# A vision-transformer tower on one core: features made one block later, and the class tokens' router ahead of the hand-over to round 1

## The chip, the core and the metric

The kernel runs on one core of a Trainium2 chip. The time is that of one execution on the device in microseconds. The median of three runs of the kernel before is 548.87 us (548.74 to 549.02).

## What is computed

Input are four images x of 3 x 512 x 192 and one class token of 192 values. Everything is float32. The reference, cut to what matters:

```
# tokenizer: each value times six frequencies, sine and cosine, then one projection
xb = 2.0 * jnp.pi * xyz[..., None] * freq_bands
feat = jnp.concatenate([jnp.sin(xb), jnp.cos(xb)], axis=-1).reshape(b, n, -1)
h = jnp.einsum('bnf,of->bno', feat, W)                  # 6912 features -> 192
h = jnp.concatenate([cls_tok, h], axis=1)               # a class token in front
h = h + attn(layernorm(h))                              # linear attention with a forget gate
h = h + ffn(layernorm(h))                               # router, 8 experts top-2, shared branch
# attention: q, k, v, gates; cumulative sums over the tokens; layer norm; @ Wo
# ffn: probs = softmax(x @ router_w); gates, idx = top_k(probs, 2)
#      alpha * shared + (1 - alpha) * routed, alpha = sigmoid(x @ sg_w + sg_b)
```

The attention's cumulative sums run over the 513 tokens of an image. The class token stands first and is the same in all four, so the kernel computes it once (in two equal rows) and lets each image start from its state.

## The kernel before

The program is written by hand, engine by engine: five blocks of code (SyncE, GpSimd, ScalarE, VectorE, TensorE), each a list of calls whose order is the order in which that engine works. Engines wait for each other through semaphores (`wait_ge`), and no scheduler moves anything.

**Rounds and blocks.** The work runs in rounds. Round b (0 to 3) builds the features of image b and projects them. A round has nine blocks k = 0 to 8, written (b,k) below. Each block takes six feature planes of 128 x 512: three sines and three cosines. It passes four engines:
- GpSimd (POOL), `rounds(b, k)`, line 449: three roundings of x times a frequency. It waits until TensorE is done with the block three back, since the features lie in a ring of `SLOTS` = 3.
- VectorE (DVE), `remainders(b, k)`, line 908: three remainders. In round 0 also the absolute value (line 915), which in later rounds ScalarE takes.
- ScalarE (ACT), `sines(b, k)`: sine (line 557) and cosine (line 560), from round 1 on with an Abs (line 554) ahead.
- TensorE (PE), `project(b, k)`, line 1479: 24 matmuls, two records each in the profile. A block inside a round starts with its sines and needs the cosines half way. The first and the last block of a round (k = 0 and 8) go token tile by token tile and wait for sine and cosine both.

**Beside the blocks**, each round b does the attention and the front of the router of the tokens made in round b - 1, cut in steps `attn0` to `attn8`. In round 0 these are two copies of the class token, a = 0: tiles of 2 rows. The steps stand between the blocks on each engine: `attn5` is the norm of the attention's output, `attn6` its transposed copy with scale and bias, `attn7` the residual and the next norm, `attn8` the split of the normed rows into a high and a low part (`xh_ready`, `xl_ready`). Then `router(a)` follows: on TensorE the matmuls with the router's weights (lines 1656 to 1660), on VectorE the copy of the logits and a chain of top-2 steps (lines 1090 to 1107), on ScalarE one Exp (line 678), on VectorE `gates(a)`. In before, the router of the tokens of round b - 1 stands in round b, for the class tokens thus in round 1: on TensorE behind block (1,0) and `attn1(1)`'s transposes.

**Other steps in round 0.** `split_hi_piece(0)` and `(1)` on ScalarE (lines 698 and 699) and `split_piece(0)` and `(1)` on VectorE (lines 1213 and 1216) split the shared weights in a high and a low part. `weight_high(k)` on ScalarE (line 567) and `weight_low(k)` on GpSimd (line 460) do that to the projection's weights; `weight_low(k)` stands behind `rounds(0, k + 3)` and waits for `weight_high(k)`.

**The hand-over.** The projected tokens of a round stand in four PSUM tiles. ScalarE copies them out in `take_h(b)` (line 590), and block (b+1, 0) on TensorE waits tile by tile for these copies (`h_tile`, `h_ready`), since it overwrites the tiles. VectorE's norm of the tokens, `attn0(b + 1)`, waits for the last of them.

In round 1 the step `move_k` copies a half of K from one set of partitions to another with a DMA, ahead of `attn3(1)` on TensorE (line 1575).

After round 3 follow the shared branch (`up`, `down`), the expert tiles and the output; the change doesn't touch them.

Of the kernel before, what the change touches and what calls it, by code (L numbers as in the profile page):

```python
# [90 lines left out]
def build(nc, xT, wT, lead, cls_tok, packed, wsa, wsb, wds, wea, web, wdea, wdeb, blank, slots, ydram, out):  # L91
    with ExitStack() as ctx:
# [439 lines left out]
        def _(act):  # L532
# [215 lines left out]
            weight_high(3)  # L748
            sines(0, 6)
            weight_high(4)  # L750
            sines(0, 7)
            attn6(0)
            split_hi_piece(0)
            weight_high(5)
            sines(0, 8)
            split_hi_piece(1)
            weight_high(6)
            sines(1, 0)
            attn8(0)
            weight_high(7)  # L760
            take_h(0)

            for b in range(1, B):

                sines(b, 1)
                feature_high(b, 1)
                sines(b, 2)
                attn1(b)
                feature_high(b, 2)
                sines(b, 3)  # L770
                router(b - 1)
                odds(b)
                take_v(b, 0)
                log_odds(b)
                feature_high(b, 3)
                sines(b, 4)
                take_v(b, 1)
                powers(b)
                move_k(b)
                feature_high(b, 4)  # L780
                if b >= 2:
                    take_ranks(b - 1)
                take_k_rows(b)
                sines(b, 5)
                feature_high(b, 5)
                sines(b, 6)
                feature_high(b, 6)
                sines(b, 7)
                attn6(b)
                feature_high(b, 7)  # L790
                sines(b, 8)
                attn8(b)
                if b + 1 < B:
                    sines(b + 1, 0)
                take_h(b)
# [50 lines left out]
        def _(dve):  # L846
# [481 lines left out]
            remainders(0, 4)  # L1328
            attn2(0)
            remainders(0, 5)  # L1330
            remainders(0, 6)
            attn3(0)
            make_state()
            attn5(0)
            remainders(0, 7)
            attn6(0)
            split_piece(0)
            remainders(0, 8)
            attn7(0)
            split_piece(1)  # L1340
            remainders(1, 0)
            attn8(0)
            dve.wait_ge(split_done, SP_)
            dve.memset(spare[0:DB, 0, :], 0.0)

            for b in range(1, B):

                remainders(b, 1)
                attn0(b)
                remainders(b, 2)  # L1350
                attn1(b)
                router(b - 1)
                remainders(b, 3)
                negatives(b)
                clip_odds(b)
                gates(b - 1)
                remainders(b, 4)
                running_sum(b)
                weigh_qk(b)
# [102 lines left out]
        def _(pe):  # L1462
# [367 lines left out]
            attn8(0)  # L1830
            project(0, 8)
            pe.wait_ge(router_split, 2)

            for b in range(1, B):

                project(b, 0, range(3))
                router(b - 1, 0)
                project(b, 0, range(3, 6))
                attn1(b)
                router(b - 1, 1)  # L1840
                project(b, 1)
                attn2(b)
                project(b, 2)
                attn2b(b)
                project(b, 3)
                if b >= 2:
                    ranks(b - 1)
                attn3(b)
                project(b, 4, range(3))
                attn4(b)  # L1850
                project(b, 4, range(3, 6))
                attn5(b)
                project(b, 5)
                attn6(b)
                project(b, 6)
                attn7(b)
                project(b, 7)
                attn8(b)
                project(b, 8)
# [148 lines left out]
```

## Time and profile before

| | us |
|---|---|
| median of three runs | 548.87 |
| the profiled execution | 548.74 |
| its span in the profile | 546.9 |
| TensorE matmul busy | 532.7 (97%) |
| VectorE busy | 365.2 (67%) |
| ScalarE busy | 303.2 (55%) |
| GpSimd busy | 192.8 (35%) |
| round 0 on TensorE: first block's start to (1,0)'s start | 6.26 to 82.99 |

The span is what the hardware profiler saw, from the first to the last instruction; 1.8 us of the execution lie around it. In the timelines a row has the start in us from the span's start, the length in us, the engine, the line of the kernel, the operation, what is written and read, and how many such instructions in a row were merged; in brackets stands the idle time of the engine before it and what ended that. PE records overlap, since matmuls are pipelined.

### The profile page before, as it was taken

Reading aid. Unit: us, or ns where it says so; the run is one execution under the profiler, and the core shown is the slowest. Engines: PE = TensorE matmul, PEld = TensorE weight load, DVE = VectorE, ACT = ScalarE, POOL = GpSimd, SP = SyncE. Lnnn points to the kernel's source line nnn. Section 1 sums busy time; section 2 is a strip of 40 time slices with the busy share of each in tenths; the row PEclk is TensorE's granted clock in tenths of the full one; section 3 lists DMA queues with packets and bytes.
Section 4 is the critical chain, followed back from the end, with each engine's and each line's share of the span. In section 5 each row is a group of like instructions: output and inputs, shape, how many; then the busy total and the mean of one; then the engine's idle time right before and its main releaser. Section 6 shows DMA issues by size and latency. Waiting matters only on the chain.

```text
span 546.9 us, 9142 instructions
## 1 busy us (share of the span) xinstructions
PE 532.7 (97%) x3251; PEld 500.4 (92%) x3251; DVE 365.2 (67%) x1034; ACT 303.2 (55%) x416; POOL 192.8 (35%) x212
## 2 busy tenths in 40 slices
PE   9999999999999999999999999999998999999997
PEld 8999999899999899999989999779787899999865
DVE  8847659655777657986953984758788256666437
ACT  4495456978647884667694872463232145544410
POOL 6235436232243312855212550004402324444500
PEclk9999999999999999999999999999999999999999
DMA  8910093010100001210000010601003532431174
GB/s 329 332 41 19 20 333 128 20 23 7 40 1 20 20 1 29 77 42 1 1 1 11 30 50 1 231 11 48 31 19 121 161 123 68 151 100 52 52 219 143
DMA packets 23488, 42.49 MB, mean 78 GB/s; under 512 B 2502, under 2 KB 15044, under 8 KB 23348
## 3 DMA queue, kind: packets, MB, share of 16 engines
q1 hardware_dynamic: 19560, 33.31, 18.8%
q0 software_dynamic: 3472, 8.07, 4.2%
q10 hardware_dynamic: 412, 0.53, 0.5%
q8 instruction: 27, 0.44, 0.3%
q14 instruction: 17, 0.14, 0.1%
HBM read 31.74 MB, written 14.79 MB: 85 GB/s over the span
## 4 chain that ended last, share of the span: by engine, by line
PE 68%; DVE 21%; ACT 7%; issue 3%; another core or an unknown queue 1%; DMA 0%; ACTq 0%; DVEq 0%
PE ps L1479 27%; PE ps L1475 5%; DVE feat L908 4%; PE ps L1723 4%; PE ps L1776 2%; PE ps L1778 2%; PE ps L1477 2%; ACT feat L557 1%; ACT feat L560 1%; PE ps L1685 1%; PE ps L1754 1%; PE ps L1758 1%; PE ps L1756 1%; PE ps L1755 1%; PE ps L1757 1%
## 5 line engine op out<-in xcount | busy, mean ns | idle before, releaser
L1479 PE MATMUL ps<-w_tok,feat 128*128 128x192 f32 x1392 | 233.2, 327 | 1.6 <-ACT H L590 1.0
L1479 PEld LDWEIGHTS ps<-w_tok,feat 128*128 128x128 f32 x1392 | 226.1, 190 | 3.3 <-issue 3.3
L449 POOL TENSOR_SCALAR feat<-fx 128x512 int32<-128x512 f32 x108 | 94.9, 893 | 150.1 <-PE ps L1477 101.6
L908 DVE SCALAR_TENSOR_TENSOR feat<-fx,feat 128x512 f32<-128x512 f32 x102 | 72.9, 767 | 2.6 <-POOL feat L449 2.3
L554 ACT ACTIVATE feat<-feat 128x1536 f32<-128x1536 f32 x27 | 40.1, 1484 | 46.0 <-DVE feat L908 46.0
L557 ACT ACTIVATE feat<-feat 128x1536 f32<-128x1536 f32 x34 | 50.5, 1484 | 22.9 <-DVE feat L915 22.2
L495 POOL DMA_INDIRECT ydram<-yr,xs x39 | 37.8, 970 | 54.0 <-DVE yr L1247 54.0
L560 ACT ACTIVATE feat<-feat,half_pi 128x1536 f32<-128x1536 f32 x35 | 54.6, 1560 | 0.0
L1475 PE MATMUL ps<-w_r,X 128*128 128x384 f32 x168 | 52.0, 375 | 0.0
L692 ACT ACTIVATE s_ring<-ps 128x512 f32<-128x512 f32 x24 | 14.4, 599 | 55.2 <-PE ps L1689 45.1
L489 POOL DMA_INDIRECT slots<-pay_a,posi x17 | 17.3, 1018 | 76.7 <-DVE posi L1173 73.2
L1477 PE MATMUL ps<-w_r,f_lo 128*128 128x192 f32 x168 | 42.0, 250 | 0.0
L1723 PE MATMUL ps<-w_down,hid_ring 128*128 128x192 f32 x192 | 35.4, 328 | 2.2 <-DVE H L1205 2.2
L1723 PEld LDWEIGHTS ps<-w_down,hid_ring 128*128 128x128 f32 x192 | 31.6, 190 | 3.9 <-issue 2.9
L1477 PEld LDWEIGHTS ps<-w_r,f_lo 128*128 128x128 f32 x168 | 32.1, 191 | 0.0
L1475 PEld LDWEIGHTS ps<-w_r,X 128*128 128x128 f32 x168 | 31.6, 188 | 0.0
L1197 DVE TENSOR_TENSOR hid_ring<-s_ring,ps 128x512 f32<-128x512 f32 x24 | 16.3, 684 | 18.2 <-PE ps L1689 13.9
L896 DVE TENSOR_TENSOR f_lo<-feat,X 128x1024 fp32r<-128x1024 f32 x21 | 26.5, 1262 | 1.6 <-ACT X L577 1.6
L714 ACT ACTIVATE xhr<-ps 128x256 fp32r<-128x256 f32 x39 | 15.0, 384 | 21.4 <-PE ps L1736 21.4
L577 ACT ACTIVATE X<-feat 128x1024 fp32r<-128x1024 f32 x21 | 22.1, 1052 | 5.0 <-DVE r L989 4.2
L1240 DVE TENSOR_TENSOR hidt<-sr,ps 128x192 f32<-128x192 f32 x39 | 13.8, 354 | 16.4 <-ACT sr L720 14.4
L720 ACT ACTIVATE sr<-ps 128x192 f32<-128x192 f32 x39 | 12.9, 330 | 20.9 <-issue 13.4
(322 smaller groups left out, 991.5 us busy)
## 6 DMA issues: line engine op xcount, KB each, us to landing
slots<-in_blank SPq DMA_DIRECT2D x1, 5031.0 KB, 19.5
w_tok<-in_wT SPq DMA_DIRECT2D x7, 576.0 KB, 8.9
fx<-in_xT SPq DMA_DIRECT2D x15, 256.0 KB, 2.8
xs<-slots SPq DMA_DIRECT2D x5, 645.0 KB, 7.0
yin<-ydram SPq DMA_DIRECT2D x8, 384.0 KB, 7.1
raw_a<-in_wea SPq DMA_DIRECT2D x4, 384.0 KB, 5.5
raw_b<-in_web SPq DMA_DIRECT2D x4, 384.0 KB, 6.1
w_tok<-in_wT SPq DMA_DIRECT2D x4, 288.0 KB, 7.9
```

The source lines that it names most:

```text
L449: ins = pool.tensor_scalar(feat[:, k % SLOTS, i, :].bitcast(I32), x[:, x_block(k), :], f_col[:, fi:fi + 1], 1.0, ALU.mult, ALU.mult)
L495: pool.indirect_dma_start(ydram, bass.IndirectOffsetOnAxis(ap=idx, axis=0), yr[:, s % NYR, :], None).then_inc(yscat[s % NYR], 16)
L554: act.activation(feat[:, k % SLOTS, 3:6, :], feat[:, k % SLOTS, 0:3, :], ACT.Abs).then_inc(abs_ready, 1)
L557: act.activation(feat[:, k % SLOTS, 0:3, :], feat[:, k % SLOTS, 0:3, :], ACT.Sin, scale=TWO_PI).then_inc(sin_ready, 1)
L560: act.activation(feat[:, k % SLOTS, 3:6, :], feat[:, k % SLOTS, 3:6, :], ACT.Sin, bias=half_pi[:, :], scale=-TWO_PI).then_inc(sin_ready, 1)
L577: act.activation(f_hi[:, k % 2, :, :].rearrange("p i t -> p (i t)"), feat[:, k % SLOTS, 6 - R3:6, :].rearrange("p i t -> p (i t)"), ACT.Co ...
L896: dve.tensor_tensor(f_lo[:, k % SLOTS, 6 - R3:6, :].rearrange("p i t -> p (i t)"), feat[:, k % SLOTS, 6 - R3:6, :].rearrange("p i t -> p ( ...
L908: ins = dve.scalar_tensor_tensor(feat[:, s, i, :], x[:, x_block(k), :], f_col[:, fi:fi + 1], feat[:, s, i, :].bitcast(I32), ALU.mult, ALU. ...
L1475: pe.matmul(ps[:, TOK[t], 0:2 * D], f, w_r[:, w_at(k) + i:w_at(k) + i + R3 + 1:R3, :], start=False, stop=False, skip_group_check=True)
L1477: return pe.matmul(out_, f_lo[:, k % SLOTS, i, tokens], w_r[:, w_at(k) + i + R3, :], start=False, stop=False, skip_group_check=True)
L1479: return pe.matmul(out_, feat[:, k % SLOTS, i, tokens], w_tok[:, w_at(k) + i, :], start=(k == 0 and i == 0), stop=(k == NG - 1 and i == 5) ...
L1723: ins = pe.matmul(ps[:, DN0 + t // 2, (t % 2) * D:(t % 2 + 1) * D], hid_ring[:, q % 3, t * P:(t + 1) * P], w_down[:, c, :], start=(c == 0 ...
```

## The change

In round 0 the order of calls is changed on three engines, and for the class tokens (a = 0) the router moves from round 1 to the end of round 0. No instruction's work changes.
- VectorE: `remainders(0, 6)` moves behind `attn5(0)`; `remainders(0, 7)` behind `split_piece(0)`; `remainders(0, 8)` behind `split_piece(1)`; `remainders(1, 0)` behind `attn8(0)` and a memset. `router(0)` stands behind it, ahead of round 1, and `gates(0)` behind `attn0(1)`.
- ScalarE: `sines(0, 7)`, `(0, 8)` and `(1, 0)` move behind `split_hi_piece(0)`, `split_hi_piece(1)` and `attn8(0)`. `router(0)` stands ahead of `take_h(0)`.
- TensorE: `router(0, 0)` and `router(0, 1)` stand behind `project(0, 8)`, ahead of round 1. For two tokens the first half holds no matmul, the second one five.

```
 # ScalarE
             weight_high(4)
-            sines(0, 7)
             attn6(0)
             split_hi_piece(0)
+            sines(0, 7)
             weight_high(5)
+            split_hi_piece(1)
             sines(0, 8)
-            split_hi_piece(1)
             weight_high(6)
+            attn8(0)
             sines(1, 0)
-            attn8(0)
             weight_high(7)
+            router(0)
             take_h(0)
...
                 sines(b, 3)
-                router(b - 1)
+                if b >= 2:
+                    router(b - 1)
...
 # VectorE
             remainders(0, 5)
-            remainders(0, 6)
             attn3(0)
             make_state()
             attn5(0)
-            remainders(0, 7)
+            remainders(0, 6)
             attn6(0)
             split_piece(0)
-            remainders(0, 8)
+            remainders(0, 7)
             attn7(0)
             split_piece(1)
-            remainders(1, 0)
+            remainders(0, 8)
             attn8(0)
             dve.wait_ge(split_done, SP_)
             dve.memset(spare[0:DB, 0, :], 0.0)
+            remainders(1, 0)
+            router(0)
...
                 attn0(b)
+                if b == 1:
+                    gates(0)
                 remainders(b, 2)
                 attn1(b)
-                router(b - 1)
+                if b >= 2:
+                    router(b - 1)
...
-                gates(b - 1)
+                if b >= 2:
+                    gates(b - 1)
...
 # TensorE
             project(0, 8)
             pe.wait_ge(router_split, 2)
+            router(0, 0)
+            router(0, 1)
...
                 project(b, 0, range(3))
-                router(b - 1, 0)
+                if b >= 2:
+                    router(b - 1, 0)
                 project(b, 0, range(3, 6))
                 attn1(b)
-                router(b - 1, 1)
+                if b >= 2:
+                    router(b - 1, 1)
```

The order on ScalarE from the middle of round 0 to the hand-over, before and after in one piece. Each row is a kind of instruction with its line; L557 and L560 are sine and cosine, L567 is `weight_high`, L698 and L699 are the weight split, L672 and L673 `attn8(0)`, L678 the router's Exp and the table load ahead of it, L590 the copies of the projected tokens:

```order
 L567 ACTIVATE w_r<-w_tok 128x384 [waits wt_in4]
-L557 ACTIVATE feat<-feat 128x1536 [waits r_ready]
-L560 ACTIVATE feat<-feat,half_pi 128x1536
 L656 ACTIVATE xt_a<-ps,pack 128x2 [waits xpose2]
 L698 ACTIVATE wa_hi<-raw_sa 128x768 [waits ws_in]
 L699 ACTIVATE wb<-raw_sb 128x768
+L557 ACTIVATE feat<-feat 128x1536 [waits r_ready]
+L560 ACTIVATE feat<-feat,half_pi 128x1536
 L567 ACTIVATE w_r<-w_tok 128x384 [waits wt_in5]
```

The sine and cosine of (0,7) stood ahead of the first weight split and now stand behind it. At the hand-over, the order on ScalarE of the kernel after the change:

```order
L672 ACTIVATE xc<-ps 128x2 [waits xpose3]
L673 ACTIVATE xc<-ps 128x2
L554 ACTIVATE feat<-feat 128x1536 [waits r_ready]
L557 ACTIVATE feat<-feat 128x1536 [waits abs_ready]
L560 ACTIVATE feat<-feat,half_pi 128x1536
L567 ACTIVATE w_r<-w_tok 128x384 [waits wt_in7]
L678 ACT_TABLE_LOAD
L678 ACTIVATE ez<-dz 2x2 [waits dz_ready]
L590 ACTIVATE H<-ps 128x192 [waits tok_tile,split_done]
```

In before, L554 to L560 stood ahead of L672, and no L678 stood between L567 and L590. A second table load, for the sine of (1,1), stands further on, ahead of its L557. TensorE between the last block of round 0 and the first of round 1, before the change (the line numbers here are those of the profile):

```order
L1479 MATMUL ps<-w_tok,feat 128x192 [waits sin_ready,wt_in8]
L1479 MATMUL ps<-w_tok,feat 128x192 x23
L1479 MATMUL ps<-w_tok,feat 128x192 [waits h_tile,sin_ready,router_split]
L1479 MATMUL ps<-w_tok,feat 128x192 x2
L1479 MATMUL ps<-w_tok,feat 128x192 [waits h_tile]
```

and after it (the lines are 7 higher there: L1486 is the block's matmul, L1663 to L1667 are the router's):

```order
L1486 MATMUL ps<-w_tok,feat 128x192 [waits sin_ready,wt_in8]
L1486 MATMUL ps<-w_tok,feat 128x192 x23
L1663 MATMUL ps<-wra_hi,xc 2x10 [waits xl_ready,xh_ready,router_split]
L1664 MATMUL ps<-wra_lo,xc 2x10
L1665 MATMUL ps<-wra_hi,xc 2x10
L1666 MATMUL ps<-wrb,xc 2x10
L1667 MATMUL ps<-wrb,xc 2x10
L1486 MATMUL ps<-w_tok,feat 128x192 [waits h_tile,sin_ready]
```

The five router matmuls of the class tokens now stand between the two blocks. On VectorE, where the remainders are L908, the absolute value L915 and the weight split L1213 and L1216, the order in before behind `attn5(0)` is this:

```order
L885 TENSOR_SCALAR xn_c<-ps,mv,y 2x192 [waits ln_step]
L908 SCALAR_TENSOR_TENSOR feat<-fx,feat 128x512 [waits n_ready]
L908 SCALAR_TENSOR_TENSOR feat<-fx,feat 128x512 x2
L915 TENSOR_SCALAR feat<-feat 128x1536 [waits r_raw]
L1039 TENSOR_SCALAR r<-ps,pack 64x2 [waits xpose2]
L1213 TENSOR_TENSOR wa_lo<-raw_sa,wa_hi 128x768 [waits split_hi]
L1216 TENSOR_TENSOR wb<-raw_sb,wb 64x768
```

The rows of this piece are the same ones after the change; what differs is that the remainders in it are those of (0,6) and no longer those of (0,7).

## Rows read from the trace of the kernel before

**Rows 1.** The page's engine table, its first entry: busy us, share of the span, instructions.
```profile
PE 532.7 (97%) x3251; PEld 500.4 (92%) x3251; DVE 365.2 (67%) x1034; ACT 303.2 (55%) x416; POOL 192.8 (35%) x212
```
**Rows 2.** PE's waits in the first 180 us: total us, times, longest.
```profile
PE ps L1479 <- ACT H L590: 1.0, 1, 1.0
PE ps L1575 <- DMA r<-r: 0.8, 1, 0.8
```
**Rows 3.** PE's timeline: the start, round 0's last blocks, round 1's first.
```profile
1.17 4.98 PE L1467 MATMUL ps<-pay_a 128*128 128x192 f32 x16 [1.17 <-DVE pay_a L1291]
...
57.24 7.97 PE L1479 MATMUL ps<-w_tok,feat 128*128 128x192 f32 x48
...
65.88 8.07 PE L1479 MATMUL ps<-w_tok,feat 128*128 128x192 f32 x48
...
74.00 7.97 PE L1479 MATMUL ps<-w_tok,feat 128*128 128x192 f32 x48
82.99 8.04 PE L1479 MATMUL ps<-w_tok,feat 128*128 128x192 f32 x48 [1.02 <-ACT H L590]
90.87 0.66 PE L1530 MATMUL ps<-pack,xn 128*128 128x128 f32 x4
...
91.72 0.25 PE L1656 MATMUL ps<-wra_hi,xc 128*2 128x10 f32 x1
...
91.91 0.17 PE L1660 MATMUL ps<-wrb,xc 128*2 128x10 f32 x1
```
**Rows 4.** DVE's timeline, 53 to 91 us: remainders, first weight split, norms.
```profile
53.30 2.05 DVE L908 SCALAR_TENSOR_TENSOR feat<-fx,feat 128x512 f32<-128x512 f32 x3
...
61.07 0.96 DVE L1213 TENSOR_TENSOR wa_lo<-raw_sa,wa_hi 128x768 fp32r<-128x768 f32 x1 [3.35 <-ACT wb L699]
62.04 1.66 DVE L1216 TENSOR_TENSOR wb<-raw_sb,wb 64x768 fp32r<-64x768 f32 x1
...
70.51 0.30 DVE L1062 TENSOR_SCALAR pay_a<-h_c,mv,y 2x64 f32<-2x64 f32 x1
...
74.33 3.26 DVE L908 SCALAR_TENSOR_TENSOR feat<-fx,feat 128x512 f32<-128x512 f32 x3
...
89.57 1.25 DVE L885 TENSOR_SCALAR xn<-H,mv,y 128x192 f32<-128x192 f32 x4
```
**Rows 5.** ACT's timeline, 56 to 84 us.
```profile
56.38 1.49 ACT L557 ACTIVATE feat<-feat 128x1536 f32<-128x1536 f32 x1 [6.05 <-DVE feat L915]
57.77 1.56 ACT L560 ACTIVATE feat<-feat,half_pi 128x1536 f32<-128x1536 f32 x1
59.23 0.33 ACT L656 ACTIVATE xt_a<-ps,pack 128x2 f32<-128x2 f32 x1
...
82.10 0.52 ACT L567 ACTIVATE w_r<-w_tok 128x384 fp32r<-128x384 f32 x1
82.51 0.99 ACT L590 ACTIVATE H<-ps 128x192 f32<-128x192 f32 x4
```
**Rows 6.** Groups by line of ACT, 50 to 100 us: count, busy us, mean ns.
```profile
L590 ACT ACTIVATE H<-ps 128x192 f32<-128x192 f32 x4 | 1.0, 342 | 0.0
```
**Rows 7.** Timelines of ACT and DVE: a table load, the router's first and last steps.
```profile
39.91 1.28 ACT L557 ACT_TABLE_LOAD   x1 [0.84 <-DVE r L989]
42.64 1.48 ACT L557 ACTIVATE feat<-feat 128x1536 f32<-128x1536 f32 x1 [1.44 <-DVE feat L915]
...
95.04 0.16 DVE L1090 COPY lg<-ps 2x9 f32<-2x9 f32 x1
...
97.36 0.20 DVE L1107 TENSOR_SCALAR dz<-lg,pack 2x1 f32<-2x1 f32 x1
...
105.35 0.20 ACT L678 ACTIVATE ez<-dz 2x2 f32<-2x2 f32 x1
```
**Rows 8.** POOL's timeline: the rounding that ran beside DVE's remainders at 74.33.
```profile
74.05 3.01 POOL L449 TENSOR_SCALAR feat<-fx 128x512 int32<-128x512 f32 x3 [0.56 <-PE ps L1479]
```
**Rows 9.** Busy time by stretch, columns PE, PEld, DVE, ACT, POOL, granted clock, DMA.
```profile
2.00:4.00 2.00, 2.00 (x8) 2.00 (x7) 1.57 (x11) 0.78 (x2) 0.45 (x1) 1.00 0.92 328
```

More of the change, by code:

```diff
@@ L750, in _ @@
             weight_high(4)
-            sines(0, 7)
             attn6(0)
             split_hi_piece(0)
+            sines(0, 7)
             weight_high(5)
+            split_hi_piece(1)
             sines(0, 8)
-            split_hi_piece(1)
             weight_high(6)
+            attn8(0)
             sines(1, 0)
-            attn8(0)
             weight_high(7)
+            router(0)
             take_h(0)
@@ L770, in _ @@
                 sines(b, 3)
-                router(b - 1)
+                if b >= 2:
+                    router(b - 1)
                 odds(b)
@@ L1330, in _ @@
             remainders(0, 5)
-            remainders(0, 6)
             attn3(0)
@@ L1334, in _ @@
             attn5(0)
-            remainders(0, 7)
+            remainders(0, 6)
             attn6(0)
             split_piece(0)
-            remainders(0, 8)
+            remainders(0, 7)
             attn7(0)
             split_piece(1)
-            remainders(1, 0)
+            remainders(0, 8)
             attn8(0)
@@ L1344, in _ @@
             dve.memset(spare[0:DB, 0, :], 0.0)
+            remainders(1, 0)
+            router(0)
             for b in range(1, B):
@@ L1349, in _ @@
                 attn0(b)
+                if b == 1:
+                    gates(0)
                 remainders(b, 2)
                 attn1(b)
-                router(b - 1)
+                if b >= 2:
+                    router(b - 1)
                 remainders(b, 3)
@@ L1355, in _ @@
                 clip_odds(b)
-                gates(b - 1)
+                if b >= 2:
+                    gates(b - 1)
                 remainders(b, 4)
@@ L1832, in _ @@
             pe.wait_ge(router_split, 2)
+            router(0, 0)
+            router(0, 1)
             for b in range(1, B):
                 project(b, 0, range(3))
-                router(b - 1, 0)
+                if b >= 2:
+                    router(b - 1, 0)
                 project(b, 0, range(3, 6))
                 attn1(b)
-                router(b - 1, 1)
+                if b >= 2:
+                    router(b - 1, 1)
                 project(b, 1)
```

## The prediction

> **What bounds the kernel now.** I read the page's engine table first, then the list of PE's waits, then the timelines of PE, DVE, ACT and POOL around the places that the change touches. The engine table says that PE is busy for 532.7 of 546.9 us [rows 1]: whatever makes PE wait is paid in full, and work taken off another engine gives nothing unless PE was waiting for it. Two of its waits for others lie where the change works [rows 2]: 1.0 us for ACT's copy of the projected tokens (`take_h(0)`, line 590) before block (1,0), and 0.8 us for the move of K before `attn3(1)`. So the change can win back at most about 1.8 us, and the question is which waits it makes. In the PE timeline [rows 3] the reader is to see that blocks (0,6), (0,7) and (0,8) start at 57.24, 65.88 and 74.00, each right behind small work, and that only (1,0) at 82.99 starts behind a gap. I call that last start T0.
>
> **Part 1: the remainders one place later.** In before, DVE makes the remainders of block k one PE block early: those of (0,6) ahead of `attn3(0)`, and those of (0,7) at 53.30 behind `attn5(0)`, with ACT's sine at 56.38, 0.86 us before PE has even begun (0,6) [rows 4, 5]. After the change each of (0,6), (0,7), (0,8) and (1,0) moves back by one place, so (0,6) takes the slot at 53.30 that (0,7) had. The sum, link by link:
> Block (0,6): its sine is the row at 56.38, 1.49 us long, so it ends at 57.87. From ACT's end to PE's start I take 0.14 us: the first H copy starts at 82.51, one takes 0.342 us, and PE starts at 82.99 [rows 3, 5, 6]. PE starts at 58.01 in place of 57.24: **0.77 us**.
> Block (0,7): in before, from ACT's cosine at 57.77 over `attn6(0)` and the first weight split to DVE's `split_piece(0)` at 61.07 it is 3.30 us [rows 4, 5]. Now `weight_high(4)` stands between as well, 0.41 us (82.10 to 82.51) [rows 5], so 61.48. DVE's piece takes 2.63 us (to 62.04 + 1.66) [rows 4]: 64.11. Only then come the remainders of (0,7), 3.08 us to ACT's start (53.30 to 56.38): 67.19. Sine 1.49 and 0.14 more: PE at 68.82. It could have started at 58.01 + 8.64 (57.24 to 65.88) = 66.65: **2.17 us**.
> Block (0,8): the cosine starts at 68.58 (1.39 us behind the sine, as 57.77 is behind 56.38). The way to DVE's second split is the same 3.30 us, with `weight_high(5)` (0.41) in place of `attn6(0)` (some 0.2 of the 0.33 us of its row at 59.23, which the next one overlaps): 72.09. DVE's `attn7(0)` stands ahead of the split; in before it was done at 70.81 [rows 4], and the remainders ahead of it now end within 0.1 us of where they did, so it doesn't bind. Split 2.63, remainders 3.08: ACT starts at 77.80. This block wants sine and cosine, 1.39 + 1.56: 80.75, PE at 80.89. It could have started at 68.82 + 8.12 (65.88 to 74.00) = 76.94: **3.95 us**.
> What hid all this before was the one block of lead, about 8 us; a chain of ACT split, DVE split, remainders and sine takes about 10.6 us a round (67.19 to 77.80), more than the 8.1 us that PE takes, so the waits grow. POOL isn't late: its `weight_low(4)` now waits until 59.75 (59.23 + 0.52) [rows 5], and the rounding of (0,8) is done by about 64, where it is wanted at 74.72. No DMA is moved past anything; the loads of x for round 1 go out later with the remainders, with a whole round to spare.
>
> **Part 2: the router of the two class tokens before the hand-over.** (0,8) ends at 80.89 + 7.97 = 88.86. Now PE does the router's five small matmuls behind it; they took 0.36 us from the first start at 91.72 to the last end [rows 3], and begin about 0.16 us before the end of the block ahead (block (1,0) ends at 82.99 + 8.04 = 91.03, the transposes behind it start at 90.87 [rows 3]): done at 89.06. DVE's chain of top-2 steps runs from 95.04 to 97.56 in before, 2.52 us [rows 7], and for the two releases around it I estimate 0.04 us each: ACT goes on at 91.66. ACT's `router(0)` stands ahead of `take_h(0)`, so all four H copies, the last of which lets DVE start its norm and the first of which lets PE start (1,0), wait for it. Its Exp is 0.20 us long, of which the next one overlaps 0.1 (as at 82.51), and a table load is 1.28 us [rows 5, 7]. The load I cost at nothing: the row at 39.91 is a load that ran while its sine still waited for the remainders until 42.64 [rows 7], so loads don't wait with their activation. It is covered by the 2.52 us of DVE's chain if ACT is free by 90.3; block (1,0)'s three activations start at about 84.2 (80.75, `weight_high(6)` 0.41, an estimated 1.0 for `attn8(0)` on ACT and DVE and for a memset, 2.05 of remainders) and take some 1.48 us each, then `weight_high(7)` 0.41: free at 89.1, or 90.3 if the remainders before them fall together with POOL's rounding, which cost 1.2 us once (3.26 against 2.05) [rows 4, 8]. Then Exp at 91.66, first H copy at 91.76, PE 0.48 us later as in before: **T0 = 92.24** against 82.99. The idle time at this place is 92.24 - 89.06 = 3.2 us against 1.02.
> The shift at T0 is thus 9.25 us: 0.77 + 2.17 + 3.95 of part 1, 2.2 of idle time more at the hand-over, 0.2 of router work that now stands before T0.
>
> **Part 3: what round 1 gives back or takes.** The five matmuls no longer stand in round 1: -0.2 us (91.72 to 91.91, and one short step more) [rows 3]. DVE loses 2.5 us of router behind `attn1(1)` and the few steps of `gates(0)` further on, ACT an Exp of 0.1 us but gains one load of the sine table, 1.28 us, ahead of (1,1)'s sine. The K move's wait of 0.8 us [rows 2] may shrink: between 0 and -0.77 us; I take -0.4, since ACT is what DVE waits for there and ACT gains little. Against that, `attn1(1)` on PE had no slack: DVE's normalized tokens were ready at 90.82 and PE took them at 90.87 [rows 3, 4]. DVE now starts the remainders of (1,1) 0.6 us earlier against T0, but beside POOL's rounding, which waited for `weight_low(7)`. By the nearest rows this is nothing (2.05) or 1.2 us (3.26) [rows 4, 8]: a wait of 0 to 0.6 us, I take 0.3.
> The Trainium skill (SBUF — State Buffer, Who interferes with whom) says that a DVE instruction with two SBUF inputs contends with a GpSimd instruction that reads SBUF, for the whole instruction. That agrees with the 3.26 us row, and by it the wait would be 0.6 instead of 0.3, which makes 557.9.
> Rounds 2 and 3 and all behind them are unchanged and shift as a whole.
> Sum: 9.25 - 0.2 - 0.4 + 0.3 = **+8.9 us**. The profiled run took 548.74 us (the median is 548.87, 0.13 more): **557.6 us**.
>
> **The rivals.**
> *PE's clock falls in the new gaps.* Idle times of 3.9 and 3.2 us don't exist in before, where the longest here is 1.0 us [rows 2]. What a cold PE costs is at the start: 16 matmul records of 128x192 in 4.98 us, 0.311 us each, where a block has 48 in 7.97, 0.166 each, although the granted clock is printed as 1.00 there too [rows 3, 9]. One such stretch costs 4.98 - 2.66 = 2.3 us. One fall gives 559.9, two give 562.2. For it: the pace at the start. Against: the gaps are short, and a full block of 8 us stands between each two of them. 17 in 100, of which 4 for two.
> The Trainium skill (TensorE: Matmul & The Clock Gate, HAM oscillation — how this bites in real kernels) has this as a rule: an idle gap long enough brings the clock back to half, 1.2 GHz of 2.4. The start's pace agrees with such a state; no row of before shows a fall after a gap. By that rule the time would be one of the two just given.
> *The table load waits with its Exp.* Then 1.28 us more at the hand-over: 558.9. Against it is the row at 39.91. 8 in 100.
> *Only the hand-over costs.* If the three-slot ring of features hid part 1, +2.0 us would be left: 550.8. It would need DVE or ACT to have the lead back, and both take their work strictly in the written order. 6 in 100.
> *Faster.* The gap of 1.02 us came from ACT doing the three activations of (1,0) ahead of `take_h(0)`, because their remainders ended only at 77.59 [rows 4]. If the features of (1,0) and the class-token router were both done by the end of (0,8), ACT would copy H tile by tile as PE finishes the tiles, and both waits of rows 2 would go: 548.74 - 1.8 = 546.9. It decides if PE's router could be reached before (0,8) ends; it stands behind (0,8) in PE's order, so the 3.2 us follow. 2 in 100.
>
> **How the numbers follow.** The forecast has 67 in 100, the clock 17, the load 8, the hand-over alone 6, faster 2. The range is 556.0 to 560.6: from the forecast with the K wait gone, no wait at `attn1(1)` and a tenth or two less at each of the eight hand-overs, up to one clock fall with 0.7 over it. Left out are two falls, the hand-over alone and faster, 12 in 100. About 0.2% (1.1 us) is what a measurement of this kernel can tell from no change: faster 0.02, within 0.01, slower 0.97.
>
> **What would show it.** In the profile of the changed kernel PE should wait for ACT's sine or cosine (line 557 or 560 of before) three times, growing, about 0.8, 2.2 and 3.9 us, and once some 3.2 us for an H copy, with DVE's small router steps and ACT's Exp in that gap; the table load should stand ahead of the end of DVE's chain. Matmuls behind the gaps at 0.166 us apart say that the clock stayed. The forecast is wrong if the waits before (0,7) and (0,8) stay under 1 us, or if PE's busy time grows.

## The result and the profile after

The changed kernel takes 561.4 us (560.6 to 562.1, four runs) against 548.81 us of the kernel before in the same comparison (548.6 to 549.0): slower by 12.6 us, ratio 1.0229 with a 95% interval of 1.0211 to 1.0247. The forecast was 557.6 us with a range up to 560.6. The direction was right; the size was 8.9 us and is 12.6, and the time lies above the range. The profiled execution took 560.57 us, its span is 558.7 us, 11.8 more than before; it is the shortest of the five on record, so the traces below explain 11.8 us and the median holds 0.8 more.

First the page's engine table and its clock line, in 40 slices, in tenths of full speed. It answers to [rows 1]:

```profile
PE 536.0 (96%) x3251; PEld 504.3 (90%) x3251; DVE 366.0 (66%) x1034; ACT 306.2 (55%) x418; POOL 188.1 (34%) x212
...
PEclk9999998999999999999999999999999999999999
```

PE's busy time has grown by 3.3 us although it has the same 3251 instructions. That is the sign that the forecast named as one that would refute it, and one slice of the clock line is no longer full. PE's waits in the stretch from 60 to 190 us of the kernel after, with total, number and longest, where [rows 2] had 1.0 and 0.8 us:

```profile
PE ps L1486 <- ACT H L590: 4.3, 1, 4.3
PE ps L1486 <- ACT feat L560: 4.0, 1, 4.0
PE ps L1486 <- ACT feat L557: 2.0, 1, 2.0
```

The K move's wait is gone, and three new ones stand there. PE's timeline of the kernel after, with the same blocks as [rows 3] (the lines are 7 higher):

```profile
57.21 8.04 PE L1486 MATMUL ps<-w_tok,feat 128*128 128x192 f32 x48 [0.16 <-ACT feat L557]
...
68.02 8.04 PE L1486 MATMUL ps<-w_tok,feat 128*128 128x192 f32 x48 [2.03 <-ACT feat L557]
...
80.25 9.72 PE L1486 MATMUL ps<-w_tok,feat 128*128 128x192 f32 x48 [3.97 <-ACT feat L560]
...
94.36 9.72 PE L1486 MATMUL ps<-w_tok,feat 128*128 128x192 f32 x48 [4.28 <-ACT H L590]
103.92 0.60 PE L1537 MATMUL ps<-pack,xn 128*128 128x128 f32 x4
```

(0,6) starts where it did (57.24), (0,7) 2.1 us later, (0,8) 6.25 and (1,0) 11.4 us later; `attn1(1)`'s transposes stand 13.05 us later. Two of the four blocks are 9.72 us long in place of 7.97 and 8.04 [rows 3], for the same 48 records. The busy time by stretch has the reason (columns: stretch and its length, PE, PEld, DVE, ACT and POOL with their instructions, granted clock, share and GB/s of DMA):

```profile
80.00:82.00 2.00, 1.75 (x8) 1.78 (x9) 1.29 (x4) 0.64 (x4) 1.40 (x2) 0.77 0.47 161
82.00:84.00 2.00, 2.00 (x8) 2.00 (x7) 2.00 (x3) 0.00 (x0) 2.00 (x3) 0.50 1.07 429
...
86.00:90.00 4.00, 4.00 (x30) 3.89 (x28) 0.00 (x0) 3.98 (x4) 0.66 (x1) 1.00 1.06 335
...
94.00:96.00 2.00, 1.64 (x6) 1.67 (x7) 2.00 (x5) 1.08 (x6) 0.00 (x0) 0.68 0.44 135
96.00:98.00 2.00, 2.00 (x8) 2.00 (x8) 1.83 (x12) 1.98 (x2) 0.00 (x0) 0.50 0.84 304
98.00:104.00 6.00, 6.00 (x38) 5.98 (x37) 5.59 (x24) 4.86 (x5) 0.00 (x0) 0.99 0.03 9
```

The granted clock falls to 0.50, that is the lower of its two levels, 1.2 GHz, within the first microsecond of each of the two blocks that stand behind a 4 us gap, and is full again before the block ends. In a stretch at 0.50 PE has 8 records in 2 us where it otherwise has some 12 to 15 (38 in 6 us, 30 in 4). The Trainium skill (TensorE: Matmul & The Clock Gate, HAM oscillation — how this bites in real kernels) has it that idle gaps between bursts of matmuls bring the clock down; here the trace agrees for the two gaps of 4.0 and 4.3 us, and no fall follows the gap of 2.0 us before (0,7).

The mean granted clock of each execution is on record too. It is 0.994 in the profiled one, which has the two stretches at 0.50, and in one other (560.57 and 560.63 us), and 0.991 in the other three (560.88, 561.92 and 562.10 us). Those three thus spent more time at the lower level, at a place that no trace shows.

The last piece is DVE's router chain at the hand-over, which in before took 2.52 us [rows 7]. DVE's timeline:

```profile
90.12 0.16 DVE L1092 COPY lg<-ps 2x9 f32<-2x9 f32 x1 [5.77 <-PE ps L1667]
...
90.49 0.52 DVE L1097 TENSOR_TENSOR key<-lg,top 2x8 f32<-2x8 f32 x1
91.05 0.63 DVE L1098 TENSOR_TENSOR key<-key,pack 2x8 f32<-2x8 f32 x1
91.71 0.15 DVE L1099 TENSOR_REDUCE top<-key 2x1 f32<-2x8 f32 x1
91.90 0.45 DVE L1100 TENSOR_TENSOR oh<-key,top 2x8 f32<-2x8 f32 x1
...
93.58 0.19 DVE L1109 TENSOR_SCALAR dz<-lg,pack 2x1 f32<-2x1 f32 x1
```

and what POOL and ACT do at that time:

```profile
90.31 2.03 POOL L449 TENSOR_SCALAR feat<-fx 128x512 int32<-128x512 f32 x3
```

```profile
89.27 1.28 ACT L678 ACT_TABLE_LOAD   x1
93.80 0.20 ACT L678 ACTIVATE ez<-dz 2x2 f32<-2x2 f32 x1 [3.25 <-DVE dz L1109]
```

The chain takes 3.65 us: three steps of 0.15 us have become 0.45 to 0.63 while POOL rounds (1,2). POOL's row is three instructions of 0.69 us, which end at 91.00, 91.67 and 92.34, and the three slow steps end at 91.01, 91.68 and 92.35: each ends together with the POOL instruction that it met. The reduction at 91.71 has one input and kept its 0.15 us. The table load ran from 89.27 to 90.55, and the Exp behind it waited for DVE until 93.80, so the load cost nothing, as forecast.

### The profile page after: what moved, and what is told of

Its sections match the earlier page's. It is cut to its first block, busy times and chain, and to the rows that moved or that the text cites. A ratio compares the mean times of both kernels' runs of the same rounds, so it can differ in the third digit from the quotient of the medians.

```text
span 558.7 us, 9144 instructions
## 1 busy us (share of the span) xinstructions
PE 536.0 (96%) x3251; PEld 504.3 (90%) x3251; DVE 366.0 (66%) x1034; ACT 306.2 (55%) x418; POOL 188.1 (34%) x212
## 4 chain that ended last, share of the span: by engine, by line
PE 81%; DVE 12%; ACT 4%; issue 2%; ACTq 0%; DVEq 0%
PE ps L1486 35%; PE ps L1482 5%; PE ps L1730 4%; PE ps L1484 2%; PE ps L1783 2%; PE ps L1785 2%; DVE feat L910 2%; PE ps L1692 2%; PE ps L1696 1%; PE ps L1694 1%; PE ps L1695 1%; PE ps L1693 1%; PE ps L1761 1%; PE ps L1762 1%; PE ps L1763 1%
## 5 line engine op out<-in xcount | busy, mean ns | idle before, releaser
L1486 PE MATMUL ps<-w_tok,feat 128*128 128x192 f32 x1392 | 236.6, 330 | 10.5 <-ACT H L590 4.3
L1486 PEld LDWEIGHTS ps<-w_tok,feat 128*128 128x128 f32 x1392 | 229.4, 192 | 12.5 <-issue 12.3
L449 POOL TENSOR_SCALAR feat<-fx 128x512 int32<-128x512 f32 x108 | 93.5, 881 | 152.4 <-PE ps L1484 104.6
L557 ACT ACTIVATE feat<-feat 128x1536 f32<-128x1536 f32 x34 | 50.5, 1485 | 31.4 <-DVE feat L917 30.6
L554 ACT ACTIVATE feat<-feat 128x1536 f32<-128x1536 f32 x27 | 40.0, 1483 | 41.5 <-DVE feat L910 41.5
L560 ACT ACTIVATE feat<-feat,half_pi 128x1536 f32<-128x1536 f32 x35 | 54.6, 1559 | 0.0
```

Of the source, the lines that this page charges most:

```text
L449: ins = pool.tensor_scalar(feat[:, k % SLOTS, i, :].bitcast(I32), x[:, x_block(k), :], f_col[:, fi:fi + 1], 1.0, ALU.mult, ALU.mult)
L554: act.activation(feat[:, k % SLOTS, 3:6, :], feat[:, k % SLOTS, 0:3, :], ACT.Abs).then_inc(abs_ready, 1)
L557: act.activation(feat[:, k % SLOTS, 0:3, :], feat[:, k % SLOTS, 0:3, :], ACT.Sin, scale=TWO_PI).then_inc(sin_ready, 1)
L560: act.activation(feat[:, k % SLOTS, 3:6, :], feat[:, k % SLOTS, 3:6, :], ACT.Sin, bias=half_pi[:, :], scale=-TWO_PI).then_inc(sin_ready, 1)
L1486: return pe.matmul(out_, feat[:, k % SLOTS, i, tokens], w_tok[:, w_at(k) + i, :], start=(k == 0 and i == 0), stop=(k == NG - 1 and i == 5) ...
```

## The experiments

My theory after the result: the waits are those of the forecast, the excess is the clock (two falls of 1.7 us, 9.72 against 8.04) and the router chain (1.1 us). Rivals: the long blocks have another reason, such as the DMAs that land at 82 to 86 us; the forecast's waits were right only by chance; one part of the change alone makes the loss. All times are medians of four or five runs beside runs of the kernel before on the same chip, which had medians of 548.83 to 548.95 us.

### Part 1 alone

The kernel after with the router calls back in round 1:

```
             weight_high(7)
-            router(0)
             take_h(0)
...
             remainders(1, 0)
-            router(0)
...
             pe.wait_ge(router_split, 2)
-            router(0, 0)
-            router(0, 1)
```

> Part 1 of the change alone: the remainders and sines of (0,6) to (1,0) one place later; the class tokens' router stays in round 1. Theory (waits plus two clock falls of 1.7 us each, one of them behind the 4 us wait before (0,8)): block (0,8) starts 6.25 us later than in before as it does after the change, runs 1.7 us longer because the granted clock is at 0.5 for 3.4 us, and the wait for the H copy before (1,0) shrinks from 1.0 to some 0.3 us, since ACT is done with (1,0) before (0,8) ends; no second fall. Sum +6.25 + 1.7 - 0.7, and the K move's wait of 0.8 may go: 555.3 to 556.2 us. Rival without a clock price (the slow blocks come from the router part): 553.6 to 554.4 us. Rival that the three-slot ring hides part 1: 549 to 550 us.

Measured: 554.44 us, +5.5, ratio 1.0096 (1.0079 to 1.0112). PE's waits from 60 to 190 us are two:

```profile
PE ps L1479 <- ACT feat L560: 4.0, 1, 4.0
PE ps L1479 <- ACT feat L557: 2.0, 1, 2.0
```

and (0,8) and (1,0) run together without a gap:

```profile
80.87 17.52 PE L1479 MATMUL ps<-w_tok,feat 128*128 128x192 f32 x96 [3.97 <-ACT feat L560]
```

The same two blocks take 15.77 us in one piece in the version that beats both kernels, further down, so 17.52 holds one clock loss of 1.75. The time is 0.9 us under the lower edge of what I expected. The wait for the H copy, 1.0 us in before, is zero and not 0.3, which is 0.3 of it; that the K move's wait is gone was in the lower edge already, and the other 0.6 us stay open. The waits and the fall are as the theory has them; the time lies at the upper edge of the rival without a clock price, so the time alone wouldn't decide, but the block length does.

### Part 2 alone

The kernel after with the old order of remainders and sines in round 0:

```
             remainders(0, 5)
+            remainders(0, 6)
             attn3(0)
...
             attn5(0)
-            remainders(0, 6)
+            remainders(0, 7)
             attn6(0)
             split_piece(0)
-            remainders(0, 7)
+            remainders(0, 8)
             attn7(0)
             split_piece(1)
-            remainders(0, 8)
+            remainders(1, 0)
             attn8(0)
```

> Part 2 of the change alone: the class tokens' router ahead of the hand-over, the order of round 0 as in before. Theory: (0,8) ends at 82.0, attn8(0)'s low part on DVE is ready only at 82.4, router matmuls to 82.9, DVE's chain of 2.5 to 3.5 us behind a memset, Exp and first H copy: (1,0) starts at 86.2 to 87.2 in place of 83.0, that is an idle time of 4.2 to 5.2 us, so the clock falls once (granted 0.5 for 3.4 us, +1.7 us). Round 1 gives back 0.2 us of matmuls and up to 0.8 us of the K move's wait. Sum +3.2 to 4.2, +1.7, -1.0: 552.7 to 553.7 us. Rival without a fall: 551.0 to 552.0 us. Rival in which both parts are needed for the loss: within 0.5 us of before.

Measured: 554.24 us (553.64 to 556.17), +5.3, ratio 1.0105 (1.0082 to 1.0129). One of PE's two waits, and the block behind the other:

```profile
PE ps L1663 <- DVE xc L1073: 0.9, 1, 0.9
```

```profile
87.59 9.62 PE L1486 MATMUL ps<-w_tok,feat 128*128 128x192 f32 x48 [4.65 <-ACT H L590]
```

One fall and a hand-over of 5.6 us of idle time in two pieces. The time is 0.5 us above what I expected: the router chain was slowed beside POOL here too and took 4.01 us (82.99 to 87.00), where I had allowed 2.5 to 3.5. Each part alone costs 5.3 to 5.5 us. Their sum is 10.8, and both together cost 12.6. The difference of 1.8 is what before's two waits of 1.0 and 0.8 us come to: each part alone wins them back, and together they can be won back only once. That is an argument from the sums; no run shows it by itself, and the clock's part also differs between these kernels.

### PE kept busy in the gaps

Ten extra matmuls, whose result isn't used, in each long gap:

```
+            def fill(n):
+                for _ in range(n):
+                    pe.matmul(ps[:, A0, 0:D], pay_a[1][:, NT, 0:P], pay_a[1][:, NT, 0:D], start=True, stop=True)
...
             attn8(0)
+            fill(10)
             project(0, 8)
             pe.wait_ge(router_split, 2)
             router(0, 0)
             router(0, 1)
+            fill(10)
```

> The kernel after the change with ten extra matmuls of 128x192 float32 (3.3 us at full clock) in each of the two gaps, behind attn8(0) and behind the class tokens' router; they write a PSUM bank that nothing uses there, and the result isn't used. The waits stay as long, only PE isn't idle in them. Theory (the excess over the forecast is the clock): granted clock 1.00 throughout, blocks (0,8) and (1,0) 8.0 us again in place of 9.7, 561.4 - 3.4 = 558.0 us. Rival (the two blocks are slow for another reason, such as the DMAs that land at 82 to 86 us): both stay at 9.7 us and the time at 561.4 us or above.

Measured: 558.61 us (558.19 to 559.32), 2.8 us under the kernel after, though PE does 20 matmuls more. Both blocks are short again, and behind the filler (in the first row; 20 records) is an idle time of 0.7 us:

```profile
76.20 3.42 PE L1479 MATMUL ps<-pay_a 128*128 128x192 f32 x20
80.33 8.04 PE L1491 MATMUL ps<-w_tok,feat 128*128 128x192 f32 x48 [0.72 <-ACT feat L560]
...
93.70 8.04 PE L1491 MATMUL ps<-w_tok,feat 128*128 128x192 f32 x48 [1.86 <-ACT H L590]
```

The clock is 1.00 in both stretches that had 0.50 after the change, while the same DMAs land:

```profile
80.00:84.00 4.00, 3.67 (x23) 3.70 (x24) 3.20 (x6) 0.72 (x4) 3.32 (x4) 1.00 0.93 335
...
94.00:98.00 4.00, 4.00 (x27) 4.00 (x25) 3.69 (x18) 3.05 (x4) 0.00 (x0) 1.00 0.50 171
```

So the length of the two blocks is the clock and not the DMAs. In the profiles (0,8) starts at 80.33 and 80.25: the filler delays nothing there. Two of the other runs (558.84 and 559.32 us) have a mean clock of 0.997 and 0.996, so even with the filler some runs have time at the lower level.

The time is 0.6 us above the expected 558.0, and this trace has the reason. With (0,8) short again DVE's router chain starts earlier and meets two pieces of POOL's work, first `weight_low(7)` and then the rounding of (1,2). It takes 4.58 us (88.52 to 93.10) against 3.65 in the kernel after, so 0.9 of the 3.4 us is lost again:

```profile
89.45 0.98 DVE L1100 TENSOR_TENSOR oh<-key,top 2x8 f32<-2x8 f32 x1
```

```profile
89.42 1.00 POOL L460 TENSOR_TENSOR w_r<-w_tok,w_r 128x384 fp32r<-128x384 f32 x1 [4.43 <-ACT w_r L567]
```

### Half as much filler

The same with `fill(5)` at both places.

> The kernel after the change with five extra matmuls (1.7 us) in each gap in place of ten, so that PE idles some 2.3 us behind them before (0,8) and 2.6 to 3.0 us before (1,0). Theory (what counts is the length of idle time in one piece; 2.0 us before (0,7) cost nothing in every run): the clock stays at 1.00 and the time is that of the ten-matmul kernel, 558.6 us. Rival (any gap of this size costs in some runs): between 558.6 and 562 us, spread by 1.7 us from run to run.

Measured: 560.87 us (560.14 to 562.39), not told apart from the kernel after (561.4). My theory was wrong. The rival comes nearer, but the falls come in every run and not in some: the mean clock is 0.988 to 0.994 in all four. The profiled run has both falls, although PE idled only 2.33 and 2.55 us in one piece behind the filler.

```profile
75.79 1.79 PE L1479 MATMUL ps<-pay_a 128*128 128x192 f32 x10
79.91 9.72 PE L1491 MATMUL ps<-w_tok,feat 128*128 128x192 f32 x48 [2.33 <-ACT feat L560]
```

The idle time of 2.03 us before (0,7) isn't followed by a fall in any of these traces, with full blocks on both sides. What decides between 2.03 us there and 2.33 us behind 1.8 us of filler stays open; I ran nothing that would tell it.

### POOL's rounding behind the router chain

```
                 for k in range(NG):
+                    if b == 1 and k == 2:
+                        pool.wait_ge(dz_ready, 1)
                     rounds(b, k)
```

> The kernel after the change, with POOL's rounding of (1,2) held back until DVE's router chain of the class tokens is done (a wait on its last step). In the kernel after, three of the chain's steps with two inputs from SBUF took 0.52, 0.63 and 0.45 us beside that rounding in place of 0.15, and the chain 3.65 us in place of 2.52. Theory (the two engines get in each other's way): the chain takes 2.5 us again, (1,0) starts 1.1 us earlier, the clock falls all the same (3.2 us idle, as far as seen 2.0 us isn't enough and 4.0 is; that is open): 560.3 us, or 558.6 if the shorter gap spares the second fall. Rival (the steps were slow for another reason): 561.4 us.

Measured: 559.05 us, with single runs at 557.5, 558.9, 559.3 and 561.0. The profiled one is the fastest. In it the chain's steps are short, and (1,0) starts behind a gap of 3.14 us at full clock:

```profile
89.95 0.16 DVE L1094 COPY lg<-ps 2x9 f32<-2x9 f32 x1 [5.78 <-PE ps L1669]
...
90.33 0.15 DVE L1099 TENSOR_TENSOR key<-lg,top 2x8 f32<-2x8 f32 x1
90.52 0.15 DVE L1100 TENSOR_TENSOR key<-key,pack 2x8 f32<-2x8 f32 x1
...
92.27 0.19 DVE L1111 TENSOR_SCALAR dz<-lg,pack 2x1 f32<-2x1 f32 x1
```

```profile
93.06 8.04 PE L1488 MATMUL ps<-w_tok,feat 128*128 128x192 f32 x48 [3.14 <-ACT H L592]
```

The chain takes 2.51 us (89.95 to 92.46) against 3.65: POOL's rounding was the cause of the slow steps in the kernel after. The Trainium skill (SBUF — State Buffer, Who interferes with whom) names just this pair, a DVE instruction with two SBUF inputs and a GpSimd instruction that reads SBUF; the trace agrees, with 0.15 us against 0.52 and 0.63 for the same two steps. The spread of 3.5 us from run to run, where the kernel before has 0.7, goes with the clock: the mean granted clock on record is 0.997 in the profiled run, whose only fall is that of (0,8), 0.994 in the runs of 558.9 and 559.3 us, and 0.991 in that of 561.0. Each 0.003 less goes with 1.5 to 2 us more. That the second fall stands behind the gap of some 3 us is argued, since only the profiled run has a trace.

### PE kept busy, and the rounding later

`fill(10)` and `fill(8)` in the gaps, and the wait on POOL of the last experiment.

> The kernel after the change with both findings taken out of it: PE kept busy in the two gaps (ten and eight extra matmuls of 128x192 in a bank that nothing uses there), and POOL's rounding of (1,2) behind the router's chain. Theory (forecast's waits were right, and what it lacked is 3.4 us of clock and 1.1 us of slowed router steps): 561.4 - 3.4 - 1.1 = 556.9 us, within 0.7 us of the forecast of 557.6 without a fall. Rival (a third cost is missing): 558.3 us or more.

Measured: 556.84 us (556.48 to 557.02), +8.0 us, ratio 1.0146 (1.0129 to 1.0163). The expectation was 556.9. Both blocks are short, at full clock:

```profile
79.91 8.04 PE L1493 MATMUL ps<-w_tok,feat 128*128 128x192 f32 x48 [0.71 <-ACT feat L562]
92.01 8.04 PE L1493 MATMUL ps<-w_tok,feat 128*128 128x192 f32 x48 [1.25 <-ACT H L592]
```

With the falls gone the spread is gone too, 0.5 us over four runs with a mean clock of 0.999 to 1.000. But the second finding isn't out of this kernel. The wait on POOL holds back the rounding of (1,2) and not `weight_low(7)` ahead of it, and the chain, which starts earlier here, meets that one:

```profile
88.10 0.16 DVE L1094 COPY lg<-ps 2x9 f32<-2x9 f32 x1 [4.10 <-PE ps L1674]
...
89.03 0.97 DVE L1102 TENSOR_TENSOR oh<-key,top 2x8 f32<-2x8 f32 x1
```

```profile
88.99 0.99 POOL L460 TENSOR_TENSOR w_r<-w_tok,w_r 128x384 fp32r<-128x384 f32 x1 [4.44 <-ACT w_r L569]
```

The chain takes 3.32 us (88.10 to 91.42) and not 2.52. So the slowed chain gave back 0.3 us in place of 1.1, and that the time met the expectation is in part luck: the median of 561.4 us, from which I subtracted, holds by its mean clock more than the two falls of 3.4 us, and this run is 0.33 us earlier than the kernel after already at (0,6) (56.88 against 57.21).

### The H copies ahead of the class tokens' Exp

```
             weight_high(7)
-            router(0)
             take_h(0)
+            router(0)
```

> The kernel after the change with ACT's H copies ahead of the class tokens' Exp. Theory (the hand-over costs because the copies wait for the router): (1,0) starts right behind the router's matmuls at about 90.1 in place of 94.4, and no second clock fall. But DVE still does the router's chain first, then remainders and norm, so the normed tokens are ready at about 100.9 and PE waits for them some 2.8 us before attn1(1), which it reached at 103.9: 561.4 - 3.0 = 558.4 us, and 1.7 more if the clock falls behind that wait (560.1). Rival (DVE isn't what comes next): the whole 4.3 + 1.7 us come back, 555.4 us. Rival (the Exp was not on the path): 561.4 us.

Measured: 561.28 us, the same as the kernel after (561.4). The number is that of the second rival, but not for its reason: the Exp was on the path. The copies are out of the way, (1,0) starts at 90.57 right behind the router's matmuls, and the wait stands one step further on, with its fall:

```profile
90.57 8.05 PE L1486 MATMUL ps<-w_tok,feat 128*128 128x192 f32 x48
102.89 1.11 PE L1537 MATMUL ps<-pack,xn 128*128 128x128 f32 x4 [4.27 <-DVE xn L887]
```

I had expected 2.8 us at this place; it is 4.27. DVE's remainders of (1,1) start at 94.33 here (93.70 in the kernel after; this run is some 0.6 us later from the start of round 0 on), and from there to the end of the norm it is 8.4 us, to 102.75, where the kernel after took 7.1, to 100.81. POOL's rounding of (1,3) now falls in the middle of the norm, as its timeline has it:

```profile
98.71 1.38 POOL L449 TENSOR_SCALAR feat<-fx 128x512 int32<-128x512 f32 x2 [5.75 <-PE ps L1486]
```

Three small steps of the norm, the last of which ends at 100.76, take 0.54, 0.63 and 0.63 us there where their like take 0.16; that is 1.3 us. One of them:

```profile
99.46 0.63 DVE L882 SCALAR_TENSOR_TENSOR ya<-y 128x4 f32<-128x4 f32 x1
```

The direction of the theory holds: DVE's chain is what the hand-over waits for, either before (1,0) or one step behind it. Moving ACT's part alone gives nothing.

### The weight splits one place later

```
             attn6(0)
-            split_piece(0)
             remainders(0, 7)
+            split_piece(0)
             attn7(0)
-            split_piece(1)
             remainders(0, 8)
+            split_piece(1)
             attn8(0)
```

> The kernel after the change, with DVE's two weight-split pieces each one place later, behind the remainders that follow them. Theory (part 1 costs because each round of ACT split, DVE split, remainders and sine takes longer than a PE block): the remainders of (0,7) are done before the split, the wait of 2.0 us before (0,7) goes; those of (0,8) wait only for attn7(0), PE waits some 1.9 us before (0,8) in place of 4.0 and its clock doesn't fall there; (0,8) starts at about 75.6 in place of 80.2: 555.0 us, still with the whole cost of the hand-over. Rival (the lateness comes from the place behind attn5(0) itself): 561.4 us.

Measured: 555.86 us (555.57 to 556.07), 5.5 us under the kernel after. The wait before (0,7) is gone, and (0,8) starts at 75.68, where I had said 75.6:

```profile
65.75 8.07 PE L1486 MATMUL ps<-w_tok,feat 128*128 128x192 f32 x48
75.68 8.04 PE L1486 MATMUL ps<-w_tok,feat 128*128 128x192 f32 x48 [1.65 <-ACT feat L560]
89.02 10.24 PE L1486 MATMUL ps<-w_tok,feat 128*128 128x192 f32 x48 [5.19 <-ACT H L590]
```

The time is 0.9 us above the expectation, since the hand-over is now a gap of 5.19 us and its block takes 10.24 us. The gap is longer because the router chain again starts earlier and meets both `weight_low(7)` and the rounding: it takes 4.56 us (83.87 to 88.43). What made part 1 expensive is the ACT and DVE split ahead of each block's remainders, and not the place behind `attn5(0)`.

### A version that beats both kernels

The kernel before with one swap in VectorE's order:

```
             attn7(0)
-            split_piece(1)
             remainders(1, 0)
+            split_piece(1)
             attn8(0)
```

> The kernel before with one swap in DVE's order: remainders(1,0) ahead of split_piece(1). Theory (in before, the gap of 1.0 us at the hand-over comes from these remainders, which start at 74.3 beside POOL's rounding and take 3.3 us): they start at about 70.9, ACT is done with (1,0) by 77.5 and copies H tile by tile, PE doesn't wait: 548.9 - 1.0 = 547.9 us. Rival (something else ends just as late, the second split for attn8(0) for one): 548.4 to 548.9 us.

Measured: 546.5 us (546.16 to 547.88, five runs) against 548.9, ratio 0.9965 (0.9952 to 0.9979). That is 1.4 us better than the expected 547.9. The remainders start at 70.95 and take 2.06 us, ACT copies the tiles of H as PE finishes them, and PE doesn't wait at the hand-over, all as the theory has it. What I hadn't expected is that the K move's wait of 0.8 us is gone as well; why, no run shows. Its blocks (0,8) and (1,0) stand in one row, and PE starts `attn3(1)` at 119.19 in place of 121.44:

```profile
74.00 15.77 PE L1479 MATMUL ps<-w_tok,feat 128*128 128x192 f32 x96
...
119.19 0.49 PE L1575 MATMUL ps<-pack,r 128*128 128x128 f32 x3
```

The next run adds to this, for round 1 alone, `router(0)` on DVE behind `remainders(1, 3)` and `gates(0)` behind the running sum.

> The same, and DVE's router of the class tokens behind remainders(1,3) and their gates behind the running sum, for round 1 alone. Theory (the K move's wait of 0.8 us comes from ACT, which starts (1,3)'s sines 0.5 us late behind DVE's router): that wait shrinks to 0.0 to 0.3 us, 547.9 - 0.6 = 547.3 us. Rival (ACT's own work sets the K move): 547.9 us.

Measured: 546.48 us, ratio 0.9957 (0.9943 to 0.997), the same as without it. It couldn't show what it was made for, since the wait that it should remove was gone already.

## Why the prediction was wrong, step by step

- **The bottleneck, and that each new wait is paid in full:** right. PE's waits from 60 to 190 us went from 1.8 to 10.3 us.
- **Block (0,6), 0.77 us:** wrong by this amount. It starts at 57.21 against 57.24. The attention's norm on DVE ahead of it was done earlier, so the remainders start at 52.50 and not 53.30. Of these 0.8 us, 0.35 are already there at 22.41 against 22.76 on PE, before any changed call. The other 0.45 are one step of the norm, which in before met POOL's `weight_low(4)` and ended with it, at 51.42 and 51.41; after the change that step takes 0.15 us, and `weight_low(4)` runs at 59.03. In before:

```profile
50.82 0.60 DVE L880 SCALAR_TENSOR_TENSOR ya<-y 2x1 f32<-2x1 f32 x1
```

```profile
50.41 1.00 POOL L460 TENSOR_TENSOR w_r<-w_tok,w_r 128x384 fp32r<-128x384 f32 x1 [0.16 <-ACT w_r L567]
```

- **(0,7), 2.17 us, and (0,8), 3.95 us:** right, 2.03 and 3.97. The cause is shown by the experiment that puts the splits later.
- **The hand-over, 3.2 us of idle time:** 4.28. The failed term is DVE's chain, taken at 2.52 us from round 1: it is 3.65 us beside POOL's rounding. I did weigh this meeting of the two engines, with its row, but only for the remainders; that POOL would round (1,2) during the router chain I had not worked out. My own times held it: with ACT free at 89.1 behind `weight_high(7)`, `weight_low(7)` and then the rounding would run on POOL from about 89.1, while I had the chain run from 89.1 to 91.66.
- **The table load at nothing:** right.
- **Round 1, -0.3 us:** the five matmuls and the K move's whole 0.8 us came back, and `attn1(1)` doesn't wait. From 13.05 us at `attn1(1)` to 11.8 at the end the kernel gives back 1.25 us, 0.95 more than I took.
- **The clock, at nothing in the sum, 17 in 100 as a rival and 4 in 100 for two falls:** this is the step that failed most. Both gaps of about 4 us are followed by a fall in the profiled run, and the size was off the other way: I priced a fall at 2.3 us from the slow start, and it costs 1.7 (9.72 - 8.04). Two of them are 3.4 us, where the median misses the forecast by 3.8 (561.4 - 557.6). The other terms came out 1.1 higher for the chain, 0.8 lower for (0,6) and 0.95 lower for round 1; with them 8.9 becomes 11.7, of the 11.8 us of the profiled run. The 0.8 us by which the median lies above that run goes with the lower mean clock of three of the others. As evidence against it I gave that the gaps are short and a full block stands between them; the trace of before has no gap of this length, so it couldn't carry a chance as low as that. The range should have reached 562.2, the value I gave for two falls.
- **Faster, and only the hand-over:** both fell, as the waits show. What I described in the rival that ends faster, features of (1,0) done by the end of (0,8), is what the version that beats both kernels does, without the router.

Without the falls the change costs 8.0 us (556.84), against 8.9 in the forecast. In that trace (1,0) starts at 92.01 where the forecast has 92.24, so ahead of round 1 the earlier (0,6) and the one slowed router step nearly cancel. The rest of the difference is what round 1 gives back: from 9.02 us at (1,0) to 7.8 at the end.

## What to carry to other kernels

When TensorE is the bound, a new wait of a few microseconds must be priced twice: its length, and the clock that may fall behind it. Here a fall costs some 1.7 us and came behind every traced gap of some 4 us or more, and such a kernel also scatters more from run to run. Ask what a lead hides before it is taken away: here one block of lead hid a chain of 10.6 us a block while TensorE needs 8.1, and without the lead each block was later than the last. The price of a chain of small dependent steps depends on what runs beside it. When it moves onto the critical path, look at what GpSimd does at the new place and not at the old one, and look again when anything ahead of the chain gets faster: with (0,8) 1.7 us shorter the same chain went from 3.65 to 4.58 us.

## What was not expected of the hardware

- The granted clock fell to 0.50 behind gaps of 3.97 and 4.28 us, and also behind 2.33 and 2.55 us of idle time that followed 1.8 us of filler; it didn't behind 2.03 us between full blocks, nor behind 3.14 us in one run of the kernel with the later rounding. Which of these decides stays open. A fall costs 1.7 us, less than the slow start of 2.3 us suggests.
- DVE steps on two rows of eight values with two inputs, 0.15 us each alone, take 0.45 to 0.63 us while POOL works on 128x512, and up to 0.98 us beside `weight_low(7)` of 1.00 us. Each such step ends with the POOL instruction that it met, so the delay is what is left of that instruction and doesn't shrink with the step. A chain of tiny steps can pay it again with each POOL instruction.
- One swap of two calls in VectorE's order gave 2.4 us, more than the wait of 1.0 us at which it aimed.
